# Flamingo block on one core: the causal mask of the maximum pass is added by TensorE instead of VectorE

**Profiler page.** How to read it: one execution, slowest core, us unless ns; L and a number is a source line. 1 busy time by engine, 2 the same in 40 slices (tenths; PEclk the granted TensorE clock), 3 DMA queues, 4 the chain that set the end, 5 groups by cost and what they waited for, 6 DMA issues and landing times.

```text
span 1368.2 us, 21611 instructions
## 1 busy us (share of the span) xinstructions
PE 1314.2 (96%) x7144; PEld 642.2 (47%) x7145; DVE 895.0 (65%) x2069; ACT 709.0 (52%) x1039; POOL 334.1 (24%) x544
## 2 busy tenths in 40 slices
PE   7988999999999999999999999889999999999997
PEld 4645333333333333333333333345556777777775
DVE  6768888998989989989999898454422222222221
ACT  4635777777777777777777777632111222222221
POOL 5656111131131221311311212210000333333331
PEclk9999999999999999999999999999999999999999
DMA  7765222322322322323223223247022112111111
GB/s 244 227 203 167 70 77 77 106 96 71 120 85 86 112 74 92 105 77 106 94 84 115 81 92 124 86 165 317 1 66 76 31 31 36 33 31 31 31 31 23
DMA packets 80265, 129.08 MB, mean 94 GB/s; under 512 B 15729, under 2 KB 50289, under 8 KB 79153
## 3 DMA queue, kind: packets, MB, share of 16 engines
q1 hardware_dynamic: 71600, 117.72, 25.6%
q0 software_dynamic: 7296, 9.97, 4.4%
q10 hardware_dynamic: 1280, 0.27, 0.1%
HBM read 82.17 MB, written 45.36 MB: 93 GB/s over the span
## 4 chain that ended last, share of the span: by engine, by line
PE 88%; DMA 2%; issue 2%; DVE 1%; ACT 1%; POOL 0%; SPq 0%; POOLq 0%; ACTq 0%; DVEq 0%
PE ps L736 20%; PE ps L886 13%; PE ps L623 13%; PE ps L718 13%; PE ps L899 7%; PE ps L838 6%; PE ps L849 4%; PE ps L721 2%; PE ps L910 2%; PE ps L635 2%; PE ps L692 1%; PE ps L627 1%; DMA k_parts<-arena 1%; PE ps L631 1%; DMA k_parts<-work 1%
## 5 line engine op out<-in xcount | busy, mean ns | idle before, releaser
L1045 ACT ACTIVATE arena<-ps 128x1024 f32<-128x1024 f32 (+1 forms) x512 | 489.4, 995 | 184.3 <-PE ps L718 131.3
L1319 DVE TENSOR_REDUCE mx<-ps 128x1 f32<-128x512 f32 (+1 forms) x832 | 511.9, 662 | 56.5 <-PE ps L623 43.0
L736 PE MATMUL ps<-arena 128*32 128x512 f32 (+5 forms) x2432 | 290.9, 525 | 14.7 <-issue 13.5
L1216 POOL TENSOR_SCALAR_AFFINE_SELECT arena<-arena 128x128 f32<-128x128 f32 x256 | 75.4, 295 | 566.1 <-ACT arena L1045 561.7
L623 PE MATMUL ps<-arena 96*128 96x512 bf16 x576 | 198.2, 383 | 4.3 <-DMA arena<-k_parts 3.7
L718 PE MATMUL ps<-arena 98*128 98x512 bf16 x624 | 198.2, 380 | 2.2 <-ACT arena L1045 1.8
L886 PE MATMUL ps<-arena,work 128*128 x608 | 186.4, 460 | 0.6 <-issue 0.6
L1607 DVE TENSOR_TENSOR work<-work,ps 128x352 f32<-128x352 f32 x76 | 39.6, 521 | 179.1 <-ACT work L1118 179.1
L886 PEld LDWEIGHTS ps<-arena,work 128*128 128x128 f32 x608 | 112.5, 190 | 57.4 <-issue 1.2
L736 PEld LDWEIGHTS ps<-arena 128*32 128x32 f32 (+1 forms) x2432 | 58.2, 108 | 151.3 <-issue 148.8
L1316 DVE CUSTOM_DVE_ANT_0 ps<-ps,causal 128x128 f32<-128x128 f32 (+3 forms) x256 | 118.1, 523 | 11.2 <-PE ps L631 11.2
(11 more groups left out here) (171 smaller groups left out, 1343.8 us busy)
## 6 DMA issues: line engine op xcount, KB each, us to landing
arena<-in_experts SPq DMA_DIRECT2D x8, 2176.0 KB, 16.1
o_parts<-work SPq DMA_DIRECT2D x63, 256.0 KB, 7.6
arena<-k_parts SPq DMA_DIRECT2D x48, 198.1 KB
arena<-k_parts SPq DMA_DIRECT2D x48, 132.1 KB
k_parts<-work SPq DMA_DIRECT2D x16, 300.0 KB, 4.0
q_parts<-work SPq DMA_DIRECT2D x12, 384.0 KB, 4.2
arena<-q_parts SPq DMA_DIRECT2D x48, 96.0 KB
work<-recip_rows SPq DMA_DIRECT2D x16, 256.0 KB
```

Source lines behind the costliest of these rows:

```text
L736: mm = pe.matmul(ps[32 * q:32 * q + VW, 6, b0:b1], vst[0:kn, r % VR, TT + kt if cross else kt, :], pr[0:kn, c0:c0 + b1 - b0], start=(phase ...
L1045: act.activation(pr[:, c0:c0 + n], ps[:, 2 * (g % 2):2 * (g % 2) + 2, :].rearrange("p b n -> p (b n)")[:, 0:n], ACT.Exp, scale=SCALE).then ...
L1216: pool.affine_select(out=exps, in_=exps, pattern=[[1, P]], compare_op=ALU.is_ge, fill=0.0, base=0, channel_multiplier=-1).then_inc(S["mask ...
L1319: return dve.tensor_reduce(m, out, AX_X, ALU.max)
```

**Starting point.**

| what | value |
| --- | --- |
| median of 3 runs | 1370.2 us (1369.95 to 1371.38) |
| the profiled execution | 1369.95 us, span 1368.2 us |
| mean granted TensorE clock | 0.991 |
| PE (TensorE matmul) busy | 1314.2 us, 96% |
| DVE (VectorE) busy | 895.0 us, 65% |
| ACT (ScalarE) busy | 709.0 us, 52% |
| POOL (GpSimd) busy | 334.1 us, 24% |
| from 300 to 400 us: PE / DVE / ACT busy | 98.05 / 90.19 / 72.36 us of 100 |

**Reference program.**

```python
scale = np.float32(1.0 / np.sqrt(D))
att = jnp.einsum('bhqd,bhkd->bhqk', q, k) * scale
causal = jnp.tril(jnp.ones((T, T), bool))
att = jnp.where(causal[None, None], att, -jnp.inf)
y = jnp.einsum('bhqk,bhkd->bhqd', jax.nn.softmax(att, axis=-1), v)
attc = jnp.einsum('bhqd,bhkd->bhqk', qc, kc) * scale
y = y + jnp.einsum('bhqk,bhkd->bhqd', jax.nn.softmax(attc, axis=-1), vc)
```

**Patch.**

`maskq` holds, as bf16, 128 columns of the upper triangle (-1e30 above the diagonal, 0 elsewhere), and next to it 128 columns of -1e30 throughout. TensorE adds it to a piece by a product with the identity, in the same accumulation group as the scores. The piece "pair" now takes 2 x 256 columns, with the second half of the first query tile masked in full. VectorE then reduces the three pieces with the plain maximum that the cross pieces use.

```diff
-PAIR = [(0, 0), (1, P)]
...
-        causal = sb("causal", [P, T], BF16)
+        maskq = sb("maskq", [P, 2 * P], BF16)
...
                 elif kind == "pair":
-                    for qt, c0 in PAIR:
-                        mm = pe.matmul(out[:, c0:c0 + (qt + 1) * P], qs[:, qt * P:(qt + 1) * P], ks[0:KROWS, 0:(qt + 1) * P],
-                                       start=True, stop=True)
+                    pe.matmul(out[:, 0:2 * P], identb[:, :], maskq[:, :], start=True, stop=False)
+                    pe.matmul(out[:, 0:P], qs[:, 0:P], ks[0:KROWS, 0:P], start=False, stop=True)
+                    pe.matmul(out[:, 2 * P:4 * P], qs[:, P:2 * P], ks[0:KROWS, 0:2 * P], start=True, stop=False)
+                    mm = pe.matmul(out[:, 3 * P:4 * P], identb[:, :], maskq[:, 0:P], start=False, stop=True)
                 else:
                     qt = MAX_PIECES[c][1]
-                    mm = pe.matmul(out[:, 0:(qt + 1) * P], qs[:, qt * P:(qt + 1) * P], ks[0:KROWS, 0:(qt + 1) * P],
-                                   start=True, stop=True)
+                    n = (qt + 1) * P
+                    pe.matmul(out[:, 0:n], qs[:, qt * P:(qt + 1) * P], ks[0:KROWS, 0:n], start=True, stop=False)
+                    mm = pe.matmul(out[:, n - P:n], identb[:, :], maskq[:, 0:P], start=False, stop=True)
                 return mm
...
+                elif piece[0] == "pair":
+                    m, out = mneg[:, 0, 0:2], out.rearrange("p (q k) -> p q k", q=2)
                 else:
-                    for qt, c0 in PAIR if piece[0] == "pair" else [(piece[1], 0)]:
-                        scores = out[:, c0:c0 + (qt + 1) * P]
-                        ins = dve.tensor_tensor_reduce(scores, scores, causal[:, T - (qt + 1) * P:T], 1.0, -3e38,
-                                                       ALU.add, ALU.max, mneg[:, 0, qt:qt + 1])
-                    return ins
+                    m, out = mneg[:, 0, piece[1]:piece[1] + 1], out[:, 0:(piece[1] + 1) * P]
                 return dve.tensor_reduce(m, out, AX_X, ALU.max)
...
-                    dve.tensor_copy(causal[:, T - P:T], masks[:, 0:P])
-                    dve.memset(causal[:, 0:T - P], 0.0)
+                    dve.tensor_copy(maskq[:, :], masks[:, 0:2 * P])
```

**Predicted.** The prediction took TensorE to bound the attention loop and added 17 us for the mask columns, nothing for VectorE or later stages: 1370.2 + 17 = 1387 us, between 1383 and 1391.

**Effect.** The edit cost 1.2% of the run time.

The changed kernel takes 1388.56 us (median of 4 runs, 1386.09 to 1390.41); the kernel before took 1370.79 us (4 runs) beside it. The ratio is 1.0124, with a 95% interval from 1.0100 to 1.0147, which on 1370.8 us is 17 us more (13.7 to 20.2); the two medians lie 17.8 us apart. That is slower by 1.2%, and by the amount forecast.

What follows compares the result with a forecast made beforehand.

Steps and rivals of the forecast that it cites:

- VectorE's saving: Self-attention maximum pass: three plain reductions, estimated 1.8 us, replace four masked ones of 1.94 us; about 0.1 us saved, off the path.
- TensorE sets the pace: Attention loop: one head takes 11.7 us, its last-ending chain is 98% matmuls and 2% "issue", with nothing of VectorE.
- The price of the columns: Mask products on TensorE: 640 columns per head at 0.417 ns each, 0.267 us; by pipelined starts 0.28 us.
- The weight loads are hidden: Added mask products on TensorE: their weights load beside the matmul before them, so no time was added for loads.
- The way to the other side: Attention loop: VectorE, 90% busy, paces through the ring of three banks; 64 times 0.1 us off, 1364 us; faster: chance 0.03.
- all of it lies on the path: Attention loop: the added mask columns' whole time counts in each of 64 heads, 17 to 18 us in all.

**Why the prediction was right.**

The prediction said that TensorE alone sets the pace of the attention loop, that the change puts 640 more columns on it per head at 0.417 ns each, 64 times, that VectorE's saving is off the path, and so 1387 us; 1388.56 us were measured.

**The main cause of the 17 us** is the 640 columns of mask products that TensorE streams per head, in a stretch where it never pauses. The head period went from 11.66 to 11.94 us, and 64 x 0.28 us are 17.9 us. With the mask products added to the kernel before, and VectorE's masked reductions kept, the kernel took 1.24% more, the same as the changed kernel. With the mask products left out of the changed kernel it took what the kernel before takes (ratio 0.9999, 0.9986 to 1.0012) and the period was 11.66 us again.

**TensorE sets the pace: right.** The chain of waits of the kernel before was 98% matmuls and had no VectorE in it, and VectorE was seen waiting for pieces, in all 57.9 us from 200 to 860 us. In the changed kernel these waits are 82.5 us; with the mask products added and VectorE's work kept they are 67.9. Where one product of 512 columns was doubled in a gapless place of the kernel before, the period grew by the 0.21 us that those columns take.

**The price of the columns: right.** The slope between the durations for 128 and 512 columns gave 0.267 us a head for 640 columns, the distance of starts 0.28 us; the trace after shows 0.28 us. The duration in a row (219 ns for 128 columns) is not a price: it includes the latency of the pipe, and by the durations (0.27 and three times 0.22 us) the four products would have been 0.93 us a head, 60 us in all. The Trainium skill, "TensorE: Matmul & The Clock Gate", section "Back-to-back issue gap", gives N / 2.4 + 2.5 ns from start to start for an isolated product of N columns at the full clock: an estimate of 277 ns for the four, and the trace agrees with 0.28 us at a granted clock of 1.00. The same section has about 81 ns for a product of 128 columns in a stream of weight loads and products; by that figure the change would have cost more. The trace shows 0.05 to 0.06 us for each, although every one of them had its own weight load, and the measurement decides.

**The weight loads are hidden: right, with a floor.** The prediction let the weights of the added products load beside the matmul before them. Each new product brings a load of 128 columns of weights, 0.10 us long by its row, and yet products of 128 columns start only 0.05 to 0.06 us before the next. With the products cut to 32 columns the kernel took 0.36% more than before (0.23 to 0.49%), 0.10 us a head where the columns alone would be 0.053. So a product of 32 columns costs some 0.03 us from start to start, not 0.013, and at 128 and 256 columns no such floor is felt. Narrower ones were not tried.

**VectorE's saving: right in kind, slightly small.** Forecast at about 0.1 us a head, with 1.8 us for the three plain reductions, it was 0.15 us (1.94 to 1.79). It moved nothing: with that saving alone, and no mask products, the kernel stayed within 0.14% of before. The way to the other side that the prediction named, VectorE pacing through the ring of banks and 1364 us, would have shown in that very run.

**What the prediction left out.** It took "all of it lies on the path" from the chain of waits, without asking where in a head the products go. That holds only because of where the products were put. TensorE does stand still once in a head (the 2% "issue" of that chain), for 0.22 us ahead of the first values products, waiting for ScalarE to copy out the row of maxima: those products start 0.60 us after the last maximum piece, and later values products 0.31 us after theirs, so 0.29 us are slack. A product of 512 columns doubled there cost nothing (ratio 1.0002, 0.9992 to 1.0012), doubled at a gapless place 0.83% (0.61 to 1.04%). Whether the mask products themselves would be free there is not shown: 640 columns put into an unused bank at the gap cost 0.83% (0.60 to 1.05%), because they had to wait 0.21 us for VectorE to free that bank. Their 0.28 us alone would just fit into the 0.29, by this sum and no run. No version of the change with its masks in the slack was tried.

**What to carry to other kernels.**

Before moving work from one engine to another, ask which of the two the others wait for: here VectorE was 90% busy and still had nothing to gain, while every column on TensorE was paid in full. Price a product in a stream by the distance between starts, or by the slope between two widths, never by the duration in the row. And look for the place where the pacing engine stands still: a product of 512 columns was free there, as it brought no wait of its own and was shorter than the slack, and cost its whole length at a place without slack.

**What the runs showed of the hardware beyond that.**

Products with 96, 98 and 128 rows followed each other with no visible price for the change: 96x384 to 128x128 to 98x512 started 0.17 and 0.05 us apart (505.21, 505.38, 505.43), which is their columns. Going over to the fp32 values products of 32 weight columns does cost something: they start 0.31 us after a product whose 512 columns take 0.21, so 0.10 us, at three of the four places in a head where values products begin, and before the change too. Whether the type, the 32 columns or something else makes it, no run separates. In the run with narrow mask products the last of them sat at that change, and the values started 0.33 us after the 512-column product ahead of both (511.78 to 512.11), only 0.02 more; there a narrow product is nearly hidden, while one of 128 columns at the same place cost 0.06 us (505.87 to 506.24, 0.37 us).
